# First attention of a four-layer transformer: two pairs of lead instead of four, sixteen mask halves on VectorE, V bias by a one-row matmul

### What is the reference?

```python
query = _split_heads(q @ Wq + bq)          # 16 heads x 256 x 8
key_ = _split_heads(k @ Wk + bk)           # 16 heads x 512 x 8
value = _split_heads(v @ Wv + bv)
scores = jnp.einsum('bhqd,bhkd->bhqk', query, key_) * scale
scores = jnp.where(mask == 0, NEG_INF, scores)
attn = jax.nn.softmax(scores, axis=-1)
ctx = jnp.einsum('bhqk,bhkd->bhqd', attn, value)
...
return ctx @ Wo + bo
```

### What does the change do?

The first attention's lead falls from four pairs to two. The halves whose mask VectorE adds are now i = 5, 7, 9, ... 23 (odd ones) and 25, 26, 27, 29, 30, 31, with nothing on VectorE below 4: sixteen in place of twelve. The mask columns are made by GpSimd, not VectorE. The V bias comes by a matmul of a row of ones with the bias row, and ScalarE copies V out where VectorE added the bias; V is projected into bank 6 in place of bank 5, after the queries have left it. Of the first three `ks` loads, one is issued by ScalarE's queue. The load of the mask rows waits for the context, and SyncE's later loads wait for x.

```diff
@@ NarrowKV.tensor_v
         if self.layer == 0:
             pe.wait_ge(*c.attn_vo_in.at(16))
+            pe.wait_ge(*c.rows_in.at(16))
         for k in range(KC):
-            ins = pe.matmul(self.banks[1][:, k * P:k * P + P], c.ctxT[:, k * P:k * P + P], self.w[:, 2, :],
-                            start=True, stop=True, skip_group_check=True)
+            out = self.banks[1][:, k * P:k * P + P]
+            if self.layer == 0:
+                pe.matmul(out, c.ones[0:1, :], c.rows[0:1, ROWS["bv"]:ROWS["bv"] + D], start=True, stop=False, skip_group_check=True)
+            ins = pe.matmul(out, c.ctxT[:, k * P:k * P + P], self.w[:, 2, :], start=self.layer > 0, stop=True, skip_group_check=True)
         ins.then_inc(s["v_mm"].sem, 1)
@@
-    def vector_v(self, dve):
...
@@ NarrowKV.sync_in
-        self.load(sp, slice(0, 1), s["ks_in"])
+        self.load(sp, slice(0, 1), s["ks_in"], range(PARTS) if self.layer > 0 else (0, 2))
@@
+    def scalar_in(self, act):
+
+        act.wait_ge(*self.s["kd_out"].at(16 * PARTS))
+        act.wait_ge(*self.core.kd_zeros.at(16))
+        self.load(act, slice(0, 1), self.s["ks_in"], (1,))
@@ NarrowAttention
-        return self.biased and (i % 2 != 0 or i % 8 == 6) or self.masked and i >= 4 * self.lead and i % 4 != 0
+        return self.biased and (i % 2 != 0 or i % 8 == 6) or self.masked and i > 3 and i % 4 in ((1, 2, 3) if i >= 4 * (HP - 2) else (1, 3))
@@ gpsimd
         for b in range(HP):
+            if b == 1 and self.masked:
+                self.mask_columns(pool)
@@ tensor
         self.leading(pe, 0)
         self.leading(pe, 1)
+        idle = c.ps[6]
         if project_values is not None:
+            pe.wait_ge(*s["q_p0"].at(2))
             project_values(pe)
+            idle = c.ps[4]
...
@@ vector_max
-        if self.masked:
-            self.mask_columns(dve)
-            values_in(dve)
@@ build
-        kv0 = NarrowKV(c, 0, (c.ps[7], c.ps[5]), None)
-        at0 = NarrowAttention(c, 0, n0, kv0, lead=4)
+        kv0 = NarrowKV(c, 0, (c.ps[7], c.ps[6]), None)
+        at0 = NarrowAttention(c, 0, n0, kv0)
-        at0.bank_waits, at0.late_waits = [kv0.s["ch"].at(1)], [kv0.s["v_cp"].at(1)]
+        at0.bank_waits, at0.late_waits = [kv0.s["ch"].at(1)], []
@@ sync
                 sp.dma_start(c.attn_w[0][:, 0:2, :], dram["attn_w0"][:, 0:2, :]).then_inc(c.attn_w_in[0].sem, 16)
+                sp.wait_ge(*m["x_in"].at(16))
                 sp.wait_ge(*m["zero"].at(2))
@@ scalar
                 load(c.cols[:, :], "cols", c.cols_in)
+                act.wait_ge(*c.ctx_in.at(16))
                 load(c.mraw, "mask_rows", m["mask_in"])
...
                 at0.project_scalar(act)
+                kv0.scalar_in(act)
                 act.wait_ge(*c.vs_ones.at(2))
+                kv0.scalar_v(act)
                 at0.scalar(act)
```

More of the change, by code:

```diff
@@ L299, in sync_rest, with load @@
         self.load(sp, slice(1, GROUP), self.s["ks_rest"])
-    def load(self, sp, heads, signal):
+    def scalar_in(self, act):
+        act.wait_ge(*self.s["kd_out"].at(16 * PARTS))
+        act.wait_ge(*self.core.kd_zeros.at(16))
+        self.load(act, slice(0, 1), self.s["ks_in"], (1,))
+    def load(self, eng, heads, signal, blocks=range(PARTS)):
         c = self.core
         to, of = (w.rearrange("r (g i) t -> r g i t", i=GROUP) for w in (c.ks[:, :, :], c.kd))
-        for block in range(PARTS):
-            sp.dma_start(to[block * PART_ROWS:block * PART_ROWS + PART_ROWS, :, heads, :], of[:, :, heads, :]).then_inc(signal.sem, 16)
+        for block in blocks:
+            eng.dma_start(to[block * PART_ROWS:block * PART_ROWS + PART_ROWS, :, heads, :], of[:, :, heads, :]).then_inc(signal.sem, 16)
 class NarrowAttention(Stage):
@@ L498, in tensor @@
         pe.wait_ge(*s["q_p0"].at(2))
-        keep_warm(c, pe, c.ps[6], 2)
+        keep_warm(c, pe, idle, 2)
         self.leading(pe, 2)
-        keep_warm(c, pe, c.ps[6], 3)
+        keep_warm(c, pe, idle, 3)
         self.shifts(pe, 0)
@@ L596, in scalar, with vector_max @@
             act.activation(c.attT[:, q * P:q * P + P], c.ps[(6, 2)[q]][:, 0:P], ACT.Copy).then_inc(s["a_cp"].sem, 1)
-    def vector_max(self, dve, values_in=None):
+    def vector_max(self, dve):
         c, s, lead = self.core, self.s, self.lead
@@ L667, in mask_rows, with mask_columns @@
         dve.tensor_scalar(c.mrow[:, q, :], c.mraw[:, q, :], 0.0, -BIG, ALU.is_equal, ALU.mult).then_inc(c.mrow_done.sem, 1)
-    def mask_columns(self, dve):
+    def mask_columns(self, pool):
         c = self.core
-        dve.wait_ge(*c.mcol_in.at(16))
+        pool.wait_ge(*c.mcol_in.at(16))
         for half in range(2):
             kc = slice(2 * half, 2 * half + 2)
-            dve.tensor_scalar(c.mcol[:, kc, :], c.mcolraw[:, kc, :], 0.0, -BIG, ALU.is_equal, ALU.mult).then_inc(c.mcol_done.sem, 1)
+            pool.tensor_scalar(c.mcol[:, kc, :], c.mcolraw[:, kc, :], 0.0, -BIG, ALU.is_equal, ALU.mult).then_inc(c.mcol_done.sem, 1)
     def vector_out(self, dve):
@@ L1913, in _ @@
                 dve.wait_ge(*c.shift_rows.at(16))
-                at0.vector_max(dve, kv0.vector_v)
+                at0.vector_max(dve)
                 dve.wait_ge(*c.cols_in.at(16))
```

### What did one profiled run look like?

How to read it: one execution, slowest core, us unless ns; L and a number is a source line. 1 busy time by engine, 2 the same in 40 slices (tenths; PEclk the granted TensorE clock), 3 DMA queues, 4 the chain that set the end, 5 groups by cost and what they waited for, 6 DMA issues and landing times.

```text
span 368.5 us, 6389 instructions; the slowest of 8 cores (361.2 to 368.5 us)
## 1 busy us (share of the span) xinstructions
PE 337.2 (92%) x2362; PEld 207.1 (56%) x2362; DVE 213.2 (58%) x579; ACT 176.9 (48%) x358; POOL 104.8 (28%) x152
## 2 busy tenths in 40 slices
PE   7889998899889998999988999999789988899885
PEld 3335534336534447989843666666479954455363
DVE  4975654783488734545547466644531239896543
ACT  3125774672458854434354433444163524566351
POOL 3300392050211100981111564454146011000000
PEclk9977999999999999999998999999999999899999
DMA  7699972006780170000390000000330000000000
GB/s 161 164 169 369 257 274 69 4 15 153 160 346 2 30 167 6 1 2 0 107 349 2 2 0 2 0 2 0 103 108 0 3 0 3 0 2 3 0 2 15
DMA packets 10692, 28.09 MB, mean 76 GB/s; under 512 B 1627, under 2 KB 5284, under 8 KB 10276
## 3 DMA queue, kind: packets, MB, share of 16 engines
q1 hardware_dynamic: 10228, 26.83, 24.9%
q10 hardware_dynamic: 432, 0.85, 1.0%
HBM read 26.18 MB, written 1.44 MB: 75 GB/s over the span
## 4 chain that ended last, share of the span: by engine, by line
PE 65%; DVE 10%; issue 8%; ACT 7%; DMA 4%; POOL 3%; SPq 0%; POOLq 0%; DVEq 0%; ACTq 0%
PE ps L857 10%; PE ps L1242 8%; PE ps L872 7%; PE ps L433 5%; PE ps L1274 4%; PE ps L451 4%; PE ps L432 4%; PE ps L416 3%; PE ps L1220 2%; PE ps L1110 2%; DVE junk L619 2%; DVE sc L629 2%; DMA ks<-k_slots 2%; PE ps L114 2%; ACT pbuf L576 2%
## 5 line engine op out<-in xcount | busy, mean ns | idle before, releaser
L619 DVE CUSTOM_DVE_ANT_0 junk<-ps,masks 128x512 bf16<-128x512 f32 x64 | 41.2, 687 | 13.2 <-PE ps L416 12.9
L857 PE MATMUL ps<-xn,weights_a 128*128 128x256 f32 x192 | 44.5, 381 | 1.3 <-ACT xn L199 1.0
L576 ACT ACTIVATE pbuf<-ps 128x512 f32<-128x512 f32 x64 | 35.8, 595 | 19.9 <-PE ps L433 19.5
L433 PE MATMUL ps<-qs,ks 98*128 98x256 bf16 (+1 forms) x192 | 38.0, 287 | 1.1 <-ACT qs L559 0.5
L857 PEld LDWEIGHTS ps<-xn,weights_a 128*128 128x128 f32 x192 | 35.2, 190 | 5.9 <-ACT xn L199 1.2
L1320 ACT ACTIVATE pbuf<-ps 128x512 f32<-128x512 f32 x32 | 19.1, 597 | 36.3 <-PE ps L1242 36.3
L114 PE MATMUL ps<-identb 128*128 128x512 bf16 (+1 forms) x123 | 33.2, 390 | 2.5 <-DVE ps L1903 2.5
L1242 PE MATMUL ps<-weights_b,ks 128*128 128x256 f32 (+1 forms) x128 | 31.3, 388 | 0.0
L1345 POOL TENSOR_TENSOR sc<-pbuf 128x512 f32<-128x512 f32 x15 | 19.0, 1267 | 39.4 <-ACT pbuf L1320 39.2
L451 PE MATMUL ps<-pbuf,vs 128*9 128x256 f32 x384 | 28.2, 384 | 1.9 <-ACT pbuf L576 1.3
L1357 DVE TENSOR_REDUCE mx<-ps 128x1 f32<-128x512 f32 x32 | 20.6, 685 | 14.3 <-PE ps L1220 14.0
(11 more groups left out here) (250 smaller groups left out, 607.1 us busy)
## 6 DMA issues: line engine op xcount, KB each, us to landing
weights_a<-in_ffn_w SPq DMA_DIRECT2D x8, 512.0 KB, 12.0
weights_a<-in_ffn_w SPq DMA_DIRECT2D x2, 2048.0 KB, 12.2
ks<-k_slots SPq DMA_DIRECT2D x9, 384.0 KB, 6.7
wide<-in_wide_w SPq DMA_DIRECT2D x1, 2048.0 KB, 24.1
weights_b<-in_ffn_w SPq DMA_DIRECT2D x4, 512.0 KB, 24.7
weights_a<-in_ffn_w1a SPq DMA_DIRECT2D x4, 512.0 KB, 8.7
weights_a<-in_ffn_w1b SPq DMA_DIRECT2D x4, 512.0 KB, 9.8
k_slots<-kparts SPq DMA_DIRECT2D x9, 128.0 KB, 2.2
```

The lines of the kernel that those rows point to most:

```text
L433: ins = pe.matmul(o, c.ks[0:R, h, kc * P:kc * P + P], c.qs[0:R, n, :], start=not extra, stop=True)
L576: act.activation(c.pT[g % 2][:, n % GROUP, 2 * hf:2 * hf + 2, :], scores, ACT.Exp).then_inc(s["exped"].sem, 1)
L619: dve.tensor_tensor_reduce(c.junk[:, k, :], c.ps[2 * (u % 2) + k][:, :], other[q], 1.0, -3.4e38, ALU.add, ALU.max, c.mx[:, q, n:n + 1]).th ...
L857: ins = pe.matmul(c.ps[i % 4][:, g * S:g * S + S], w[:, e, f * P:f * P + P], c.xnT[:, :], start=True, stop=True)
```

### What were the times without the change?

| | |
|---|---|
| median of 3 runs | 369.09 us (367.78 to 370.41) |
| profiled execution, its own time | 370.21 us |
| its span, slowest core | 368.5 us (cores 361.2 to 368.5) |
| TensorE busy | 337.2 us, 92% |
| VectorE busy | 213.2 us, 58% |
| ScalarE busy | 176.9 us, 48% |
| GpSimd busy | 104.8 us, 28% |
| VectorE maxima, L619 (three attentions) | 64 with this form, mean 687 ns |
| granted TensorE clock, tenths, slices 1 to 10 of 40 | 9 9 7 7 9 9 9 9 9 9 |

### Did it help?

Run time went up by 2.1%.

The changed kernel takes 376.4 us (median of 4 runs, 374.81 to 377.65) against 368.43 us for the kernel before in the same series, a ratio of 1.0214 with a 95% interval of 1.0138 to 1.0291: slower by 8 us.

The account below looks back on a forecast made before the run. It took the wait for keys to bound the first scores, then TensorE or VectorE the pairs; -1.4 (scores) + 1.8 (pairs 4 and 5) - 0.9 (pair 1) = -0.5 us, so 368.6 us, range 365.0 to 372.5.

Parts of the forecast that it names:

- The scores 1.4 us earlier: At the first scores: a second queue for key loads and held-back mask loads bring the scores 1.4 us earlier.
- The held-back loads: Before the first scores: holding back the mask loads should bring the first weights earlier, within the estimated 1.4 us.
- The V bias "no gain, no cost": Before the first scores: V bias and copy go to engines that are waiting then, so the time doesn't change.
- The pair loop: First attention's pairs: pairs 4 and 5 add 1.8 us together, pair 1 takes off 0.9 us, pairs 2 and 3 stay.
- pair 1: First attention: pair 1, at half clock, loses four mask matmuls of 0.21 us each, -0.9 us.
- Pairs 2 and 3: First attention: these pairs stay where they are, no change in time.
- Pairs 4 and 5: First attention: with maxima and mask adds on VectorE they grow from 3.10 to about 4.0 us, +1.8 us together.
- The slower way that was named: Before the scores TensorE stands some 5 us, clock 0.50 some 8 us longer, about 373 us; slower by over 1%: 0.16.

### Why was the prediction wrong?

The forecast was no change, 368.6 us with a range of 365.0 to 372.5; the kernel took 376.4 us, 2.1% slower. The main cause is work of GpSimd that stood between the last maxima and the second norm and that the shorter lead pushed past its slack: with two of its memsets done earlier and nothing else changed the kernel took 371.85 us, 4.5 of the 8 us. The forecast's sum had no term for GpSimd.

The shorter lead is not the whole. Put alone into the kernel before, it made 374.56 and 375.38 us of 369.3 us; but with four pairs of lead put back into the changed kernel the time was still 373.03 and 375.13 us. Each half of the change costs some 4 to 6 us without the other, and the two overlap.

- **GpSimd was left out of the sum.** It prepares rows of a later layer's K with three memsets of 3.5 us and clears a row block in 1.8 us, once it has split the last maxima. With two pairs of lead the last maxima come two pairs later, so the power of the next norm, which is GpSimd's too, starts 2.05 us behind the statistics instead of 0.32 us, on each of the eight cores: 1.73 us. TensorE stands meanwhile, the clock falls on seven cores, and the FFN behind it takes 34.93 us on the mean instead of 33.57. Together that is 3.1 of the 5.8 us that the cores' mean span grew in the two profiled executions. With two of the memsets done earlier a core's mean span over the runs fell by 3 us, from 370.2 to 367.0 us; with one of them earlier it fell to 367.2 us, and the times were 369.95 to 373.32 us. The profile before had shown it: GpSimd's last memset ended 5.26 us before the power, less than the 6 to 7 us of two pairs (3.10 us each before, 3.71 after).
- **The scores 1.4 us earlier: wrong in sign, by another wait than the keys'.** The forecast took the keys as what the first scores wait for. The last key load landed only 0.4 us earlier (21.90 against 22.31 us on the mean), and the scores came 0.88 us later, 23.52 instead of 22.64 us: on five of eight cores they waited for the shift rows behind V's projection, on one for the mask columns that GpSimd now makes. The held-back loads did less than hoped for the keys. The first weights landed 1.0 us sooner (4.75 instead of 5.76 us), but ScalarE loaded its table only behind its new wait for the context (1.28 us at 4.94 us on the slowest core, instead of at 2.56 us), so its copy of the weights began at 6.09 us on the mean, against 5.78, and the first key load was issued at 15.54 us instead of 14.62.
- **The V bias "no gain, no cost": its work was mis-sized, and TensorE was not free for it.** TensorE waited for the bias row until 15.55 us on the slowest core, and then needed 5.8 us at half clock for what took 1.16 us before; at full clock, on another core, it was 3.3 us. On most cores that is what put the first scores behind the keys, 1.6 us on the mean. Yet it is no part of the 8 us that can be taken off alone: with the bias put back on VectorE the time stayed at 376.63 us, because TensorE then stood before the keys and the clock fell there, into the pair loop (38.37 us instead of 35.78). With four pairs of lead in the changed kernel the late V delayed the scores to 27.76 us, 5.9 us behind the keys.
- **The pair loop came out right in sum, by luck in its parts.** On cores with the full clock the stretch from first scores to the residual addition grew from 33.52 to 34.3 us, +0.8, and the forecast's terms came to +0.9. The parts were off. A pair is counted here from its first score matmul to that of the next. On these cores pair 1 grew by 0.6 us (3.28 to 3.86) where the forecast took 0.9 off, a gain reckoned at half clock. Pairs 2 and 3 together fell by 0.6 us (8.34 to 7.74) where it had no change. Pairs 4 and 5 grew by 1.2 us (6.20 to 7.42) where it had 1.8, with 3.71 us each against about 4.0. Pair 6, which it left out, fell by 0.4 us.
- **The slower way that was named came true in kind, with the wrong place and size.** The forecast had TensorE standing some 5 us before the scores and the clock at 0.50 on all cores behind it. The clock did fall on seven cores, but at 12 to 18 us behind the bias row and at 60 to 70 us behind the late power; with the lead of two alone it fell while TensorE stood 6.55 us for the keys. The Trainium skill, on its page "TensorE: Matmul & The Clock Gate", part on the clock gate, states 1.2 GHz for an idle and 2.4 GHz for a busy TensorE; with that the rows agree, 0.50 being the lower level. The way was given 0.16 together with all else that is slower, too little for a change that takes TensorE's work away in three places: at the bias row, before the keys and before the second norm.

Still open is what makes up the 3 us that stay when the memsets are early. A fuller pair loop is 0.8 us of it. That the clock has a part is shown in its stage: with the memsets early, the bias on VectorE and 18 idle matmuls before the keys the pair loop shrank by 2.45 us on the mean and the mean core span from 367.5 to 366.4 us, but the median time was 372.33 us against 372.13, so how much of it reaches the slowest core is not shown. Why a dip falls in one execution into the second attention (45.7 us instead of 40.38) and in another into the wide one (81.2 instead of 77.92) was not found.

### What carries over to other kernels?

Before shortening a lead, list what each engine does once the lead is over, and subtract the shift from its slack: GpSimd had 5.26 us of slack and two pairs took more. A wait that is removed uncovers the next one: with V done 5 us sooner TensorE stood for the keys instead, and the time stayed. So fill an idle stretch of TensorE or remove it, but don't count a moved one as won. Find what the first instruction of a stage really waits for after the change, since here the keys were earlier and the scores later. Where the slowest of eight cores counts, read the stage on all eight, since the single slowest one mixes the change with dips of the clock that fall now here, now there. Sums that come out right hide parts that cancel: compare them part by part.

### What did the runs show of the hardware?

- A GpSimd memset of 4096 f32 takes 3.5 us on 1 partition and on 64 alike (1x4096 and 64x4096, both 3.51 us in the kernel before), and 1.80 us for 2048 on 3.
- A memset on GpSimd held VectorE's tensor_scalar from SBUF to SBUF back: two of them took 3.68 us together instead of 0.60, ending with the memset. The maxima, which read PSUM and a mask from SBUF, kept their 0.69 us beside the other memset. The Trainium skill, "SBUF — State Buffer", section "Who interferes with whom", has tensor_scalar among the operations that can take the port pair shared with GpSimd; the one that issues first holds it for its whole instruction and the other blocks fully. The length agrees, 3.68 us against a memset of 3.50. Which came first the rows don't show: the tensor_scalar's begins 0.02 us ahead of the memset's.
- The mask columns, two instructions from int32 to bf16 of 128x512, took 0.76 us on VectorE and 3.94 us on GpSimd. On one of the eight cores of the changed kernel the first scores waited 2.27 us with these as the last to end.
